# Sorted expert stages: row loads ahead of weight loads in SyncE's queue, token numbers copied two tiles sooner

## The diff under test

In SyncE's loop of both functions the row load of tile t+4 is issued before the weights' load of the same turn, not after it. On VectorE the token numbers of tiles 0 and 1 are copied out of the row buffers before the loop, and those of tile t+2 at the end of turn t; before, those of tile t were copied in turn t.

```diff
             for t in range(T):                  # top1_ffn, SyncE
-                weights(t + 3)
                 if t + 4 < T:
                     load(t + 4)
+                weights(t + 3)
...
+            copy_ids(0)                         # top1_ffn, VectorE
+            copy_ids(1)
             routed_gated(0)
             for t in range(T):
                 routed_gated(t + 1)
-                copy_ids(t)
                 copy_y(t)
+                if t + 2 < T:
+                    copy_ids(t + 2)
...
             for t in range(T):                  # top2_ffn, SyncE
-                weights(t + 4)
                 if t + 4 < T:
                     load(t + 4)
+                weights(t + 4)
...
+            copy_ids(0)                         # top2_ffn, VectorE
+            copy_ids(1)
             for t in range(T):
-                copy_ids(t)
                 weigh(t)
+                if t + 2 < T:
+                    copy_ids(t + 2)
```

## The computation

```python
# layer 1: a shared expert, and one routed expert (256 wide) per token,
# on the normed token times the sigmoid of its highest logit
def _swiglu(x, wg, wu, wd):
    return jax.nn.silu(x @ wg) * (x @ wu) @ wd
...
# layer 3: two experts (512 wide) of eight per token
logits = (x @ gate_w + gate_b) / TEMP
topk_vals, topk_idx = jax.lax.top_k(logits, TOP_K)
keep = jax.nn.one_hot(topk_idx, E, dtype=jnp.bool_).any(-2)
masked = jnp.where(keep, logits, -jnp.inf)
gate_probs = jax.nn.softmax(masked, axis=-1)
h = jnp.einsum('bsd,edf->bsef', x, w1) + b1
h = jax.nn.gelu(h, approximate=False)
expert_out = jnp.einsum('bsef,efd->bsed', h, w2) + b2
out = jnp.einsum('bse,bsed->bsd', gate_probs, expert_out)
mu = out.mean(-1, keepdims=True)
var = out.var(-1, keepdims=True)
out = (out - mu) / jnp.sqrt(var + EPS) * ln_g + ln_b
```

## Where the time went without the edit

| | us |
|---|---|
| median of 3 runs (lowest to highest) | 3717.55 (3713.6 to 3729.13) |
| the profiled execution: its own time | 3717.75 |
| the profiled execution: span | 3716.0 |
| TensorE matmul busy in the span | 3009.2 (81%) |

### One profiled run, no edit

The page is one execution under the profiler, slowest core; times in us unless marked ns, Lnnn a source line. Parts: engine busy times, 40 slices in busy tenths (PEclk is TensorE's granted clock), DMA queues, the critical chain, the costliest instruction groups (busy, mean ns, idle before and its releaser), DMA issues. The chain is left out here.

```text
span 3716.0 us, 73067 instructions
## 1 busy us (share of the span) xinstructions
PE 3009.2 (81%) x29473; PEld 2054.4 (55%) x29473; DVE 1999.4 (54%) x4406; ACT 1408.7 (38%) x2320; POOL 1362.3 (37%) x1365
## 2 busy tenths in 40 slices
PE   4987779999899998988668878776677999982573
PEld 2554457777667775565423333244445988871573
DVE  2655442222267775663369899854565666653123
ACT  3432233333311111431166666643233666640333
POOL 2544420000032123535357677743453111115434
PEclk8988879999999998979889999998787999995897
DMA  7000000000000001003400000000000000001354
GB/s 255 2 1 1 1 1 1 1 1 1 6 2 3 3 3 40 13 4 99 121 0 1 1 1 1 0 1 1 1 2 10 5 8 8 2 2 57 123 175 130
DMA packets 66941, 100.78 MB, mean 27 GB/s; under 512 B 6896, under 2 KB 52336, under 8 KB 66032
## 3 DMA queue, kind: packets, MB, share of 16 engines
q1 hardware_dynamic: 59440, 81.34, 7.2%
q0 software_dynamic: 7168, 14.78, 1.1%
HBM read 79.23 MB, written 25.35 MB: 28 GB/s over the span
## 5 line engine op out<-in xcount | busy, mean ns | idle before, releaser
L661 POOL TENSOR_SCALAR arena<-arena 128x4 f32<-128x4 f32 x120 | 27.5, 229 | 1520.1 <-DVE arena L653 1269.6
L2439 POOL TENSOR_TENSOR arena<-arena 128x512 f32<-128x512 f32 x256 | 319.0, 1269 | 142.7 <-ACT arena L2370 142.0
L2500 DVE TENSOR_TENSOR_SCAN arena<-ps,arena 128x512 f32<-128x512 f32 x256 | 310.5, 1213 | 40.5 <-ACT ps L2381 23.4
L2252 PE MATMUL ps<-arena,const_w 128*128 128x512 f32 x512 | 278.2, 626 | 13.3 <-DVE arena L2508 12.3
L163 PEld LDWEIGHTS ps<-L_attn_w,arena 128*128 128x128 f32 x1984 | 242.4, 194 | 53.1 <-issue 42.3
L163 PE MATMUL ps<-L_attn_w,arena 128*128 128x128 f32 x1984 | 258.7, 281 | 8.0 <-POOL arena L2452 3.4
L163 PEld LDWEIGHTS ps<-L_ffn_w,arena 128*128 128x128 f32 x2176 | 251.6, 192 | 20.4 <-issue 19.9
L163 PE MATMUL ps<-L_ffn_w,arena 128*128 128x128 f32 x2176 | 256.5, 275 | 0.0
L788 ACT ACTIVATE arena<-ps 128x512 f32<-128x512 f32 x256 | 152.1, 597 | 274.1 <-PE ps L764 274.0
L798 DVE SCALAR_TENSOR_TENSOR x_all<-ps,arena,x_all 128x128 f32<-128x128 f32 x256 | 72.1, 344 | 326.9 <-PE ps L163 326.9
L764 PE MATMUL ps<-arena,L_ffn_w 128*128 128x512 f32 x512 | 233.2, 599 | 0.0
(11 more groups left out here) (415 smaller groups left out, 6611.2 us busy)
## 6 DMA issues: line engine op xcount, KB each, us to landing
arena<-pair_w SPq DMA_DIRECT2D x40, 578.0 KB
arena<-rt SPq DMA_DIRECT2D x24, 384.0 KB
pair_in<-pair_free SPq DMA_DIRECT2D x1, 5200.0 KB, 28.7
arena<-pair_in SPq DMA_DIRECT2D x40, 130.0 KB
L_ffn_w<-L_ffn SPq DMA_DIRECT2D x1, 4120.5 KB, 14.8
arena<-ctx SPq DMA_DIRECT2D x16, 256.0 KB, 3.1
arena<-pair_out SPq DMA_DIRECT2D x16, 256.0 KB, 5.1
L_attn_w<-L_attn SPq DMA_DIRECT2D x1, 3153.0 KB, 21.5
```

What stands on the lines that cost most here:

```text
L2252: pe.matmul(acc(c), e.ident, hc(m, c), start=(k == 0), stop=(k == N - 1)).then_inc(s["acc_mm"], 1)
L2439: q.tensor_tensor(bu(m, c), du(g, c), bs(m), ALU.mult).then_inc(s["bu_done"], 1)
L2500: v.tensor_tensor_scan(hs(m, c), at(c), bu(m, c), 0.0, ALU.mult, ALU.add).then_inc(s["hs_done"], 1)
```

## Measured

Change in run time: -1.6%.

| | before | after |
|---|---|---|
| median, us (lowest to highest, 4 runs each) | 3717.48 (3713.6 to 3729.13) | 3659.08 (3653.77 to 3670.65) |
| the profiled execution: its own time, us | 3717.75 | 3670.65 |
| the profiled execution: span, us | 3716.0 | 3668.8 |
| TensorE matmul busy, us (share of the span) | 3009.2 (81%) | 3018.0 (82%) |

The ratio is 0.9842, 95% interval 0.981 to 0.9874: faster by 58.4 us in the medians. The predicted range began at 3669 us.

The account below looks back on a forecast made before the run. Both expert loops were taken to be held up by TensorE's waits for row loads. 28 us off the two-expert loop and about 8 us off the one-expert loop, 36 us off 3717.55, gave 3682 us, range 3669 to 3699.

Parts of the forecast that it names:

- the mechanism: Both expert loops: each row load goes one tile earlier, no longer behind the weights' load; 36 us off together.
- the lead: Two-expert loop: row load issued one tile earlier, so 7.0 us stand against about two tiles, 7.6 us.
- the tile two uses back: Both loops, SyncE's queue: the tile that the weights' load was said to wait for, ahead of the row load.
- the pace of a tile: Two-expert loop: about 4.1 us a tile instead of 4.87, 0.75 us on some 38 tiles, 28 us off.
- traffic would crowd: Two-expert loop: denser traffic and a small margin, hence about 4.1 us a tile, not TensorE's own 3.8 us.
- 7.0 us from the addition to the transposes: Two-expert loop: latency from 3562.80 to 3569.82, said to just fit under about two tiles, 7.6 us.
- the wait passing to the weights: One-expert loop: weights, with three buffers, become the wait; 0.65 us a pair, about 8 us over 12 pairs.
- half a microsecond ahead of the rows: One-expert loop: weights land perhaps this much before the rows, and 0.43 us of transposes leave the path.
- The way to slower: Both loops: rows ahead delay the weights, which set the pace; 0.3 us on each of 64 tiles, 3737 us; slower 0.02.

## Review

### Why the prediction was right in its direction and wrong in its size

**The main cause.** Of the 58.4 us, 47.6 us come from the loop over 40 tiles of the two-expert stage, which fell from 199.4 to 151.8 us because TensorE no longer waits for row loads there (37.1 us of waits between 3470 and 3660 us before, none after). SyncE takes its loads in order, and a row load that stood behind a weights' load could be issued only after the down matmuls and bias addition that this load waits for. With the order alone changed, the loop took 151.1 us; with the token numbers copied earlier alone, 194.8 us, and the whole kernel was no faster (ratio 0.9997, 0.9984 to 1.001). So the order did it. (The 4.6 us between loops of 199.4 and 194.8 us, each from one trace, did not show in the time of the whole kernel.)

**What bounds the kernel, and the mechanism: right, though the lead is not the only way to it.** The prediction said that the row load gains one tile of lead, about two tiles of matmuls to hide it instead of one. (The weights' load ahead of it waits, by the program, for the tile that had the same weight buffer, four tiles earlier, which the prediction called "the tile two uses back".) In the changed kernel the row load still follows a weights' load by 0.47 us, with the same bytes in front of it, but it is for a tile later: that is lead. But the lead isn't indispensable. A variant with rows first in the queue, held back until the same down matmuls and addition as before, took 153.0 us for the loop and 3664.45 us in all. There the rows no longer wait behind 578 KB of weights (2.4 us from issue to landing in the median, against 3.9 us behind them with the token numbers' copy alone changed), and leave about 1.2 us sooner after the addition. One tile of TensorE's work then just covers them. Either relief, a tile of lead or a shorter way, takes nearly all of the wait out.

The Trainium skill's page "DMA: Bandwidth & Descriptors", section "Queues, rings and completion order", says that on each DMA engine descriptors are consumed in ring order; the row load's 3.9 us behind the weights, against 2.4 us ahead of them, agrees with that.

**The step that failed: the pace of a tile.** The prediction took 4.1 us a tile and so 28 us, on the ground that traffic would crowd and that 7.0 us from the addition to the transposes just fits under two tiles of 7.6 us. The pace was 3.73 us, the matmuls' own, and the loop gained 47.6 us. The 0.37 us between the two paces make 14 us on the prediction's 38 tiles, of some 20 us that the forecast fell short. The rest is in the pace before, which was read from one pair as 4.87 us and over the whole loop was 5.0 us (199.4 us for 40 tiles). Two things behind the 4.1 us were mis-sized:

- The 7.0 us came from one of the slower turns. The chain of waits of the kernel before shows ordinary ones (line 1513 is the addition, 1351 the transposes):

```profile
3509.09 0.43 DVE arena L1513
...
3510.77 3.65 DMA arena<-pair_in
3514.46 0.44 PE ps L1351 x2
...
3528.20 0.43 DVE arena L1513
...
3529.88 3.78 DMA arena<-pair_in
3533.70 0.44 PE ps L1351 x2
```

  That is 5.37 and 5.50 us, against 7.26 us that the changed kernel has, from the addition at 3543.00 to the transposes two tiles on at 3550.26: 1.8 us to spare, not 0.6.

- Crowding did not stretch the weights' transfers; for the row loads of the changed kernel the trace gives no median. From the kernel before to the changed one the loop's traffic rose from 164 to 214 GB/s. The weights' load, in the changed kernel, took 4.0 us from issue to landing, the same as in the slower loop of the variant with the earlier copy alone, which moved 172 GB/s. TensorE was busy in all of 3470 to 3615 us:

```profile
3470.00:3615.00 145.00, 145.00 (x1000) 136.47 (x998) 40.06 (x190) 78.64 (x196) 70.79 (x74) 0.99 0.71 214
```

**A term that was missing: the clock.** Three of the 23 waits before were followed by a stretch at a low granted clock, which made the matmuls themselves slower; the prediction has no term for it. From the chain of the kernel before (line 1362 is the up matmuls), and its busy times in the stretch of the first slow group:

```profile
3475.74 4.01 DMA arena<-pair_in
...
3480.37 3.28 PE ps L1362 x8
...
3487.15 3.48 DMA arena<-pair_in
...
3491.15 1.73 PE ps L1362 x8
...
3570.25 1.73 PE ps L1362 x8
...
3599.28 3.15 PE ps L1362 x8
...
3641.38 2.99 PE ps L1362 x8
```

```profile
3479.80:3483.80 4.00, 4.00 (x13) 3.35 (x14) 0.00 (x0) 1.34 (x4) 1.08 (x2) 0.57 0.67 214
```

Eight up matmuls took 3.28 us at a granted clock of 0.57 of the full 2.4 GHz, so mostly at the lower level of 1.2 GHz; after the next wait they took 1.73 us. The three slow groups, 3.28, 3.15 and 2.99 us instead of 1.73, cost 4.2 us, so about 4 of the 47.6 us. The length of the wait doesn't tell which ones are slow: TensorE's matmuls had stood idle for 2.09, 1.93 and 2.40 us ahead of the transposes before these three, and for 3.06 us ahead of the transposes at 3569.82, after which the up matmuls took 1.73 us. With the 37.1 us of waits that makes 41 of the 47.6 us; the rest is matmul time that no run takes apart. Part of it is that two transposes take 0.44 us after a wait, at a full clock too, and 0.38 us without one.

The Trainium skill's page "TensorE: Matmul & The Clock Gate", section "HAM oscillation — how this bites in real kernels", describes a matmul loop in which each wait for DMA throttles the engine and the next tile starts cold. The three slow groups agree with it in kind; the other 20 waits, with 1.73 us after them, show that here not every wait does it.

**The one-expert stage: right in total, and in what TensorE then waits for.** Forecast were 8 us, with the wait passing to the weights, which have three buffers there; it gained 7.7 us (91.8 to 84.1 us). A pair of tiles went from 7.56 us (mean of six, 1739.06 to 1784.41) to 7.02 us (mean of ten), so by 0.54 us where 0.65 was forecast; the rest of the 7.7 us lies outside the steady pairs, such as two of 8.00 and 8.85 us in the loop before, and that it comes so near to 8 us is partly luck. The profile names ScalarE's copy as what TensorE's matmuls then wait for, 10.2 us. With a fourth weight buffer the loop took 69.3 us and the kernel 3644.51 us, so the wait was for the weights. The earlier release of the rows was not needed for most of the gain here either: with the order alone changed, and the row load held until the token numbers were copied, the loop took 86.2 us. That the weights land half a microsecond ahead of the rows, from which the 0.65 us was taken, was not measured.

**The way to slower didn't occur.** Weights delayed by rows ahead of them would have made both loops longer; both became shorter, and in the two-expert loop no wait ahead of the up matmuls was left between 3470 and 3615 us.

### What to carry to other kernels

In an engine's in-order queue of loads, a load with an early release belongs ahead of one with a late release; behind it, it inherits the other's wait, its issue time and its bytes (here 47.6 us of a loop of 199.4 us). To size such a change, take the latency from several turns of the loop rather than from the one with the longest wait, compare it with the work that will cover it, and if it fits with a microsecond to spare, forecast the bounding engine's own pace. Then ask which load still has the fewest buffers: here the weights of the one-expert stage, whose loop fell by another 14.8 us (84.1 to 69.3) with one buffer more.

### What was not expected of the hardware

A 130 KB row load took 2.4 us from issue to landing ahead of the weights' load of its turn, and 3.9 us behind its 578 KB, at 4.0 us for the weights themselves. And a loop that moves 214 GB/s beside a fully busy TensorE showed no longer landing of the weights than one with waits at 172 GB/s, 4.0 us in both. Idle stretches of TensorE of 1.93 to 2.40 us were followed by a low clock three times, and one of 3.06 us was not. The up matmuls of the one-expert stage wait for several semaphores, and the profile put their waits down to ScalarE's copy, which in the turn shown was done 0.70 us before; a fourth weight buffer removed them.
